# A vision tower's fused kernel: h2's columns of tiles 2 to 14 come by VectorE block transposition and a DRAM scratch instead of TensorE transposes; one chain for both deviations; the b table first in a step

## The edit

h2 of tiles 2 to 14 is turned by VectorE in 32 x 32 blocks from the centred `h2` into `tmp`, stored to a DRAM scratch `h2_rows` in four transfers, and loaded back as `x2_raw` in one, which lies in the memory of x2_lo. The turned tile is laid out so that chunk k is every eighth column (`x_rows_of`). The load waits for the end of tile t-1's experts, and stands in the queue between the transfers of k's rows and the store. The variances of h1 of tile t and h2 of tile t-1 share one square root and one chain of reciprocals. In a step VectorE now begins with the b table; ScalarE centres h2 before it takes k's high part. The parts not shown are semaphores, the same choice of source in `h2_low`, and one step more that stands ahead of the loop on each engine (LOOP is tiles 3 to 12 instead of 2 to 11).

```diff
-        x2_hi, x2_lo = sb("x2_hi", [P, KC, P], FR), sb("x2_lo", [P, KC, P], FR)
+        x2_hi = sb("x2_hi", [P, KC, P], FR)
+        x2_raw, x2_lo = sb_twice("x2_raw", [P, L], F, "x2_lo", [P, KC, P])
+        st = sb("st", [P, 3, 8])
+        st1, st2 = st[:, 0, :], st[:, 1:3, :]
         gate = sb("gate", [P, 2, E, E])
...
-        LOOP = range(2, TILES - 4)
+        LOOP = range(3, TILES - 3)
...
+        def turned(t):
+
+            return not isinstance(t, int) or 2 <= t < TILES - 1
+
+        def transposed_count(t):
+
+            return 3 if at(t, TILES - 1) else t + 1
+
+        def x_rows_of(x, t, k):
+
+            if turned(t):
+                return x[:, :, :].rearrange("p k n -> p (k n)").rearrange("p (n k) -> p k n", k=KC)[:, k, :]
+            return x[:, k, :]
+
+        def both_stats(par, c):
+
+            return st[:, 0:2 + par:1 + par, c]
 
...
+                    if q == Q - 1 and turned(t - 1):
+                        sp.wait_ge(h2_out, (t - 2) * 16 * Q)
                     sp.dma_start(rows_out[:, :, q * 256:(q + 1) * 256].rearrange("g r x -> r g x"),
                                  turned_of(t)[q * 32:(q + 1) * 32, :].rearrange("r (g x) -> r g x", g=G)).then_inc(k_out, 16)
...
+            def h2_rows_out(t):
+
+                sp.wait_ge(h2_turned, t - 1)
+                for q in range(Q):
+                    sp.dma_start(h2_rows[:, :, q * 256:(q + 1) * 256].rearrange("g r x -> r g x"),
+                                 tmp[q * 32:(q + 1) * 32, :].rearrange("r (g x) -> r g x", g=G)).then_inc(h2_out, 16)
+
+            def h2_columns_in(t):
+
+                if not real(t + 1):
+                    sp.wait_ge(h2_out, (t - 1) * 16 * Q)
+                sp.wait_ge(ffn_ready, t)
+                sp.dma_start(x2_raw[:, :], h2_rows.rearrange("g r l -> (g r) l")).then_inc(h2_in, 16)
+
             def step(t, par):
                 if real(t + 3):
                     load_x(t + 3)
+                if turned(t):
+                    h2_rows_out(t)
                 if real(t + 1):
                     k_rows(t + 1)
+                if turned(t):
+                    h2_columns_in(t)
                 sp.wait_ge(out_ready, t)
                 store(t - 1, 1 - par)
 
+            step(2, 0)
...
-                    pe.matmul(small[:, 0:2 * CAT], x_hi[:, k, :], wr[:, k, :, :].rearrange("p s n -> p (s n)"),
+                    pe.matmul(small[:, 0:2 * CAT], x_rows_of(x_hi, t, k), wr[:, k, :, :].rearrange("p s n -> p (s n)"),
                               start=k == 0, stop=False)
-                    mm = pe.matmul(small[:, 0:CAT], x_lo[:, k, :], wr[:, k, 0, :], start=False, stop=k == KC - 1)
+                    mm = pe.matmul(small[:, 0:CAT], x_rows_of(x_lo, t, k), wr[:, k, 0, :], start=False, stop=k == KC - 1)
...
-                product(acc_b, x_hi[:, k, :], x_lo[:, k, :], wb_hi, wb_lo, k, k == 0, False, halves)
+                product(acc_b, x_rows_of(x_hi, t, k), x_rows_of(x_lo, t, k), wb_hi, wb_lo, k, k == 0, False, halves)
 
             def experts(halves=(0, 1)):
...
-                pe.wait_ge(kt_turned, t + 1)
-                h2_transposes(t - 1, 1 - par)
+                if not turned(t - 1):
+                    pe.wait_ge(kt_turned, t + 1)
+                    h2_transposes(t - 1, 1 - par)
...
-            def h2_deviation(t, par):
+            def h2_squares(t, par):
 
                 s = st2[:, par, :]
                 act.wait_ge(h2_centred, t + 1)
                 act.activation(junk[:, :], h2[par][:, :], ACT.Square, accum_out=s[:, 2:3]).then_inc(h2_square, 1)
+
+            def h2_deviation(t, par):
+
+                s = st2[:, par, :]
+                h2_squares(t, par)
                 act.wait_ge(h2_square, t + 1)
                 act.activation(s[:, 3:4], s[:, 2:3], ACT.Sqrt, scale=1.0 / L, bias=col(COL_EPS)).then_inc(h2_dev, 1)
 
+            def both_deviations(t, par):
+
+                act.wait_ge(h2_square, t)
+                act.wait_ge(h1_stat, t * 2 + 2)
+                act.activation(both_stats(1 - par, 3), both_stats(1 - par, 2), ACT.Sqrt, scale=1.0 / L,
+                               bias=col(COL_EPS)).then_inc(devs, 1)
+
             def k_sum(t):
+                if turned(t - 1):
+                    act.wait_ge(h2_square, t)
                 act.wait_ge(h1_in, (t + 1) * 16)
                 if later(t, 1):
-                    act.wait_ge(rs1_chain, t * 4)
+                    act.wait_ge(h1_rs, t)
                 act.activation(junk[:, :], h1[:, :], ACT.Copy, accum_out=st1[:, 0:1]).then_inc(h1_summed, 1)
 
-            def k_deviation(t):
+            def k_squares(t):
                 act.wait_ge(h1_summed, t + 1)
                 act.activation(st1[:, 1:2], st1[:, 0:1], ACT.Copy, scale=-1.0 / L).then_inc(h1_stat, 1)
                 act.wait_ge(h1_stat, t * 2 + 1)
                 act.activation(junk[:, :], h1[:, :], ACT.Square, bias=st1[:, 1:2], accum_out=st1[:, 2:3]).then_inc(h1_stat, 1)
+
+            def k_deviation(t):
+                k_squares(t)
                 act.wait_ge(h1_stat, t * 2 + 2)
                 act.activation(st1[:, 3:4], st1[:, 2:3], ACT.Sqrt, scale=1.0 / L, bias=col(COL_EPS)).then_inc(h1_dev, 1)
 
             def h2_high(t):
 
-                act.wait_ge(h2t_ready, t + 1)
-                act.activation(x2_of(t)[0][:, :, :].rearrange("p k n -> p (k n)"), turnp[:, :], ACT.Copy)\
+                if turned(t):
+                    act.wait_ge(h2_in, (t - 1) * 16)
+                    source = x2_raw[:, :]
...
                 act.activation(hw_hi[:, :], small[:, 0:P], ACT.Copy).then_inc(hwt_hi, 1)
 
             def step(t, par):
-                act.wait_ge(ffn_ready, t - 1)
-                h2_high(t - 1)
-                k_sum(t)
-                k_deviation(t)
+                if turned(t - 1):
+                    h2_squares(t - 1, 1 - par)
+                    k_sum(t)
+                    k_squares(t)
+                    h2_high(t - 1)
+                    both_deviations(t, par)
+                else:
+                    act.wait_ge(ffn_ready, t - 1)
+                    h2_high(t - 1)
+                    k_sum(t)
+                    k_deviation(t)
                 if real(t + 2):
                     x_rows_twice(t + 2)
                     exp_and_sin(t + 2)
+                h2_centre(t, par)
                 if real(t + 1):
                     k_high(t + 1)
-                h2_centre(t, par)
-                h2_deviation(t, par)
+                if at(t, TILES - 1):
+                    h2_deviation(t, par)
                 gated_high(t - 1)
 
...
-                pool.wait_ge(h2t_ready, t + 1)
-                pool.wait_ge(h2_dev, t + 1)
+                pool.wait_ge(h2_square, t + 1)
+                if turned(t):
+                    pool.wait_ge(h2_turned, t - 1)
+                else:
+                    pool.wait_ge(h2t_ready, transposed_count(t))
...
-                dve.tensor_tensor(s[:, 4:5], s[:, 5:6], s[:, 7:8], ALU.mult).then_inc(s_chain, 1)
+                dve.wait_ge(s_chain, n * 3 + 3)
+                dve.tensor_tensor(s[:, 4:5], s[:, 5:6], s[:, 7:8], ALU.mult).then_inc(done, 1)
+
+            def both_reciprocals(t, par):
+
+                squares, dev, var, inv, part = (both_stats(1 - par, c) for c in (2, 3, 4, 5, 6))
+                n = (t - 3) * 4
+                dve.wait_ge(devs, t - 2)
+                dve.tensor_scalar(var, squares, 1.0 / L, LN_EPS, ALU.mult, ALU.add)
+                dve.reciprocal(inv, dev).then_inc(dev_chain, 1)
+                dve.wait_ge(dev_chain, n + 1)
+                dve.tensor_tensor(part, var, inv, ALU.mult).then_inc(dev_chain, 1)
+                dve.wait_ge(dev_chain, n + 2)
+                dve.tensor_tensor(part, part, inv, ALU.mult).then_inc(dev_chain, 1)
+                dve.wait_ge(dev_chain, n + 3)
+                dve.tensor_scalar(part, part, -0.5, 1.5, ALU.mult, ALU.add).then_inc(dev_chain, 1)
+                dve.wait_ge(dev_chain, n + 4)
+                dve.tensor_tensor(var, inv, part, ALU.mult).then_inc(h1_rs, 1)
 
             def attention_residual(t, par):
 
                 dve.wait_ge(attn_ready, t + 1)
-                dve.wait_ge(rs1_chain, t * 4 + 4)
+                dve.wait_ge(h1_rs, t + 1)
                 dve.scalar_tensor_tensor(h2[par][:, :], acc_a[:, :], st1[:, 4:5], h1[:, :], ALU.mult, ALU.add,
                                          accum_out=st2[:, par, 0:1]).then_inc(h2_ready, 1)
...
                 dve.wait_ge(cat_ready, t + 1)
-                dve.wait_ge(rs2_chain, t * 4 + 4)
+                if turned(t):
+                    dve.wait_ge(h1_rs, t + 2)
+                else:
+                    dve.wait_ge(h2_rs, transposed_count(t))
...
                 hi, lo = x2_of(t)
-                dve.tensor_tensor(lo[:, :, :].rearrange("p k n -> p (k n)"), turnp[:, :],
+                source = x2_raw[:, :] if turned(t) else turnp[:, :]
```

(74 more changed lines are left out.)

## What the kernel has to compute

```python
h = tok(log_dt, Lambda, x, 1024)               # (16, 128, 1024): real part of sum over 64 n of W * exp(dt*Lambda*pos)
h = h + layernorm(h) @ (w_attn * block_mask).T   # block_mask: 32 x 32 blocks
z = layernorm(h)
logits = z @ W_router.T + b_router               # 8 experts, rank 16
h = h + (z @ W_base.T + b_base) + lora_experts(z, sparsemax(logits))
```

## The kernel as it stood

| what | value |
|---|---|
| median of 3 runs | 514.4 us |
| the profiled execution's own time / its span | 514.02 us / 512.2 us |
| PE busy | 480.5 us (94%) |
| PEld busy (weight loads) | 404.4 us (79%) |
| DVE busy | 397.6 us (78%) |
| ACT busy | 262.7 us (51%) |
| POOL busy | 118.1 us (23%) |
| granted TensorE clock, mean | 0.998 |
| chain that ended last | PE 84%, ACT 6%, DVE 4%, issue 2% |
| DMA, mean over the span | 40.83 MB, 80 GB/s |

### Its profile

How to read it: one execution, slowest core, us unless ns; L and a number is a source line. 1 busy time by engine, 2 the same in 40 slices (tenths; PEclk the granted TensorE clock), 3 DMA queues, 4 the chain that set the end, 5 groups by cost and what they waited for, 6 DMA issues and landing times.

```text
span 512.2 us, 7485 instructions
## 1 busy us (share of the span) xinstructions
PE 480.5 (94%) x2475; PEld 404.4 (79%) x2475; DVE 397.6 (78%) x860; ACT 262.7 (51%) x478; POOL 118.1 (23%) x107
## 2 busy tenths in 40 slices
PE   2388889999999999999999999999999999999995
PEld 1266778788888888888888888888888888888884
DVE  7899989998988788787888887887878888653241
ACT  3779894854645646372727455463727274232200
POOL 0742885503030201103030302011030303030311
PEclk9999999999999999999999999999999999999999
DMA  8995040121212130302121221304031212212011
GB/s 295 404 330 110 6 139 28 54 81 47 83 45 83 34 94 0 106 22 84 44 82 46 51 77 37 91 0 107 20 88 42 83 41 57 67 42 83 1 41 41
DMA packets 28764, 40.83 MB, mean 80 GB/s; under 512 B 10760, under 2 KB 21192, under 8 KB 28744
## 3 DMA queue, kind: packets, MB, share of 16 engines
q1 hardware_dynamic: 28368, 40.49, 26.2%
q10 hardware_dynamic: 376, 0.10, 0.1%
HBM read 23.80 MB, written 16.78 MB: 79 GB/s over the span
## 4 chain that ended last, share of the span: by engine, by line
PE 84%; ACT 6%; DVE 4%; issue 2%; POOL 1%; DMA 0%; DVEq 0%; ACTq 0%; POOLq 0%
PE acc_b L483 37%; PE acc_a L483 31%; PE turnp L467 5%; PE small L507 4%; PE turnp L476 3%; PE small L509 1%; PE acc_b L403 1%; ACT wa_raw L699 1%; PE acc_b L423 1%; ACT wa_hi L704 1%; ACT wb_hi L725 1%; PE acc_b L447 1%; ACT x_hi L762 1%; DVE wb_lo L1141 1%; PE xps L457 1%
## 5 line engine op out<-in xcount | busy, mean ns | idle before, releaser
L1028 POOL TENSOR_TENSOR h<-h,bias 128x1024 f32<-128x1024 f32 x16 | 38.5, 2409 | 323.8 <-ACT st L778 268.3
L483 PE MATMUL acc_b<-wb_hi,x_hi 128*128 128x512 f32 x256 | 83.9, 404 | 0.1
L483 PE MATMUL acc_a<-wa_hi,x_hi 128*128 128x512 f32 x256 | 82.6, 399 | 1.5 <-issue 0.8
L483 PE MATMUL acc_b<-wb_lo,x_hi 128*128 128x512 f32 x256 | 80.5, 390 | 0.0
L483 PE MATMUL acc_b<-wb_hi,x_lo 128*128 128x512 f32 x256 | 80.5, 390 | 0.0
L483 PE MATMUL acc_a<-wa_hi,x_lo 128*128 128x512 f32 x256 | 80.4, 390 | 0.0
L483 PE MATMUL acc_a<-wa_lo,x_hi 128*128 128x512 f32 x256 | 80.4, 390 | 0.0
L797 ACT ACTIVATE x_hi<-turnp 128x1024 fp32r<-128x1024 f32 x16 | 16.4, 1025 | 79.7 <-PE turnp L476 79.7
L483 PEld LDWEIGHTS acc_b<-wb_lo,x_hi 128*128 128x128 f32 x256 | 48.1, 188 | 10.4
L483 PEld LDWEIGHTS acc_b<-wb_hi,x_lo 128*128 128x128 f32 x256 | 48.1, 188 | 10.4
L483 PEld LDWEIGHTS acc_a<-wa_hi,x_lo 128*128 128x128 f32 x256 | 48.0, 188 | 10.3
(11 more groups left out here) (202 smaller groups left out, 897.9 us busy)
## 6 DMA issues: line engine op xcount, KB each, us to landing
h<-rows_out SPq DMA_DIRECT2D x16, 512.0 KB, 3.3
out<-h SPq DMA_DIRECT2D x15, 512.0 KB
rows_out<-b_sb SPq DMA_DIRECT2D x56, 128.0 KB, 2.3
mask_raw<-in_L_attn_mask SPq DMA_DIRECT2D x8, 512.0 KB, 9.6
wa_raw<-in_L_attn_weight SPq DMA_DIRECT2D x8, 512.0 KB, 10.3
wb_raw<-in_L_ffn_W_base SPq DMA_DIRECT2D x8, 512.0 KB, 14.1
rows_out<-tmp SPq DMA_DIRECT2D x8, 128.0 KB, 2.3
xn<-in_x SPq DMA_DIRECT2D x15, 64.0 KB
```

The source lines that it names most:

```text
L483: return pe.matmul(cols, a, rows, start=first, stop=last)
L1028: pool.tensor_tensor(h2[par][:, :], h2[par][:, :], bias[:, :], ALU.add).then_inc(bias_added, 1)
```

## A guess before measuring

TensorE, busy for all of a 28.13 us step, was taken as the bound; without transposes but with slower router loads its step becomes about 27.9 us, 13 steps saving 3.5: 514.4 - 3.5 = 510.9, stated as 510.7 us, range 504.5 to 516.5.

## Measured

New time over old: 1.0649, so slower.

The changed kernel takes 547.56 us (median of 6 runs, 546.9 to 550.92), the kernel before beside it 514.36 us: a ratio of 1.0649 (95% interval 1.0631 to 1.0668), 33 us slower. 510.7 us was forecast.

A forecast was written before the change was run, and what follows sets the result against it.

The forecast's parts named there:

- TensorE bounds the loop, and dropping the transposes is worth 13 x 0.87 = 11.3 us: In the loop, TensorE is busy all 28.13 us of a step; removing h2's eight transposes saves 11.3 us before give-backs.
- A strided load costs 37 ns more: In the 16 short router products, weights read with a step of eight elements add 37 ns each, 0.6 us a step.
- The 0.228 us of a 512-column product hide the load: In the 48 512-column products, 0.228 us each should hide the 37 ns more of a strided load.
- strongest way to the slower side: Strided loads also unhidden behind 512-column products: 15 ns on each of 48, 5.9 us slower, 520.3 us; slower side's chance 0.23.
- the router's term: In the router's 16 short products, strided weight loads should show, costing 16 x 0.037 = 0.6 us a step.
- VectorE's circuit stays just under TensorE's step: In the loop, VectorE's circuit with added block transposition and wait for ScalarE takes 27 to 27.7 us, just under TensorE's.
- h2's columns are back about 4 us into a step: Both transfers of h2 land about 4 us after a step begins; its low part is wanted only 10.9 us after.

## Afterwards

### Why the prediction was wrong

The main cause, stated outright: the change stores h2's turned tile so that TensorE's stationary operand is read with a step of eight float32 elements (32 bytes), and such a load lets a product through only every 0.24 us instead of every 0.12. TensorE was the bound, busy in all of its 28.13 us step, and the step became 30.32 us. With the dense read alone put back, and the block transposition, both transfers and the joint chain of the two deviations kept, the kernel took 503.48 us; with the strided read alone put on the kernel before, in 14 steps, it took 563.04. Both of these take wrong columns, so they show what the read costs and are no kernels to use.

- **TensorE bounds the loop, and dropping the transposes is worth 13 x 0.87 = 11.3 us.** Right, within 0.6 us. The changed kernel with dense reads gained 10.7 us (514.19 to 503.48).
- **A strided load costs 37 ns more.** This is the step that failed: a term of the sum mis-sized. It was taken from the plain float32 transposes ahead of the loop (1.17 us for eight instead of 0.87). In the float32r products the gap between two router products went from 115 to 237 ns (1.84 and 3.79 us for 16), 122 ns more, and the router's 16 loads cost 1.93 us a step where 0.6 was forecast (router alone read densely: step 28.39 us instead of 30.32). Why those transposes lose less with the same step of eight elements is not settled.
- **The 0.228 us of a 512-column product hide the load.** This failed with it. The base products came every 0.25 to 0.26 us (3.10 us for 12), and the 48 of a step cost 1.17 us, 24 ns each. A load every 0.237 us is 9 ns too long for 0.228; where the other 15 ns come from is not shown. The same surplus stands where the weights are read with a smaller step: with a step of four elements a load came every 0.230 us and a product lost 15 ns, with a step of two every 0.12 us and it lost 5 ns. The forecast had named this as its strongest way to the slower side, with 15 ns a product. That rival's 520.3 us was short mostly because the router's term in it was still 0.6 us.
- **VectorE's circuit stays just under TensorE's step.** Right as far as the runs show: with dense reads TensorE stepped every 27.22 us and was busy for all of it, so VectorE's circuit is no longer than that; the upper part of the forecast 27 to 27.7 us falls. In the changed kernel its block transposition waited for ScalarE, 1.45 us where 1.5 to 2.3 had been estimated, here in VectorE's timeline, with the wait in brackets:

```profile
230.77 1.28 DVE L1363 SCALAR_TENSOR_TENSOR h<-acc_a,st,h 128x1024 f32<-128x1024 f32 x1 [0.85 <-issue]
...
233.51 2.13 DVE L1420 STREAM_TRANSPOSE tmp<-h 128x1024 f32<-128x1024 f32 x1 [1.45 <-ACT h L817]
```

- **h2's columns are back about 4 us into a step.** Nearly right: 3.3 us. SyncE's queue issued the load at 219.83 us, 0.04 into the step that began at 219.79; ScalarE began on it at 223.14, in its timeline:

```profile
223.14 1.06 ACT L866 ACTIVATE x_hi<-x_raw 128x1024 fp32r<-128x1024 f32 x1 [1.44 <-DMA x_raw<-h_rows]
```

- **Left out altogether:** the granted clock. It was whole through the loop before. In the changed kernel it fell to 1.2 GHz in three of 13 steps, as the slow router products ended, up to 1.32 us each, about 4 us. With the router's weights read densely the loop's clock stayed whole, and the mean clock of its runs was 0.994 to 0.999 instead of 0.982 to 0.988. That the slow products bring the fall about is argued from this; how they do it is not shown.

The account of the 33 us: 13 x (-0.87 + 1.95 + 1.15), less 0.04 that the attention product's stretch shrank, is 13 x 2.19 = 28.5 us, and three steps of up to 1.32 us more are 4.0. Some 0.9 us are left over.

The range was too narrow for what its price rested on: a load's cost was carried over from another kind of product, in which it was never hidden behind 512 columns. It ended at 516.5 us and so left out even the 520.3 us of the forecast's own rival, which had a chance of 0.23 on its side.

### What to carry to other kernels

When data is moved to spare TensorE a transposition, ask first in what layout the stationary operand will lie, and if some engine must skip through memory, let it be one off the critical path and keep TensorE's weights dense. The first part is what these runs show; a kernel that makes another engine skip was not run here. A hidden load is cheap, though not quite free, while it is well shorter than the product behind which it hides (5 ns a product with a step of two elements), and nothing hides it behind a product that is shorter than it: the router's 16 products cost 1.93 us of a step, the base's 48 only 1.17. Price a changed access pattern by rows of the same kind of product, and the shortest products first.

### What the runs showed of the hardware

With float32r weights of 128 x 128 a step of one, two, four and eight elements gave loads of 188, 193, 310 and 330 ns in the base product, steps of 27.22, 27.53, 29.75 and 30.32 us, and kernels of 503.5, 506.7, 538.4 and 547.6 us, where those at two and four are one run each. So the break lies between 8 and 16 bytes. Advanced Engine Details and Errata of the Trainium skill, section SBUF Cachelines, says that an access needs at least two hits on a 16-byte line to absorb the memory's latency. By that rule a step of two is free and a step of four is not, and these runs agree with it but for the 0.31 us that a step of two cost, against 2.53 for four. By the rule alone four and eight would cost the same; eight cost 3.10 us. The Trainium skill's page SBUF — State Buffer, section Door 1: The DMA port swizzle, says that one can stride for free by 4 float32; here such a read added 2.53 us to a loop step of 27.22 us, so the measurement decides against it.

The clock fell to 1.2 GHz while TensorE had no idle gap that the profile shows: its busy time in the 31.64 us step is 31.64 us. What went before was 3.8 us of short products, one every 0.237 us with its slow load. Ten other steps of the same kernel had the same products before and kept the full clock.
